# Edge lists of a two-layer metaformer: which one-hot stands still and which streams in the histogram products

## Chip, cores and metric

The program runs on one core of a Trainium2 chip. The metric is the device time of one execution in microseconds, lower is better. Five engines work side by side: TensorE (PE in the rows; its weight loads are PEld), VectorE (DVE), ScalarE (ACT), GpSimd (POOL) and SyncE (SP), which here only issues transfers.

## What is computed

The reference is a metaformer of two layers on an input of 8 x 32 x 32 positions with 256 channels (8192 tokens). Each layer has a mixer (attention with a decay mask in layer 0, a 3x3 convolution in layer 1) and a mixture of experts whose gates come from a graph attention over an edge list of 1,048,576 edges:

```python
src = jnp.concatenate([edge_index[0], loops])
dst = jnp.concatenate([edge_index[1], loops])
...
e = jax.nn.leaky_relu(a_src[src] + a_dst[dst], negative_slope=0.2)
...
denom = jax.ops.segment_sum(ee, dst, num_segments=M)
...
agg = jax.ops.segment_sum(msg, dst, num_segments=M)
```

The edge indices are drawn over 65,536 nodes, of which 8192 exist here. An edge whose source lies past the end reads the last node, and an edge whose destination lies past the end is dropped. So many edges into each existing destination have the same source, the last node, and the kernel only has to count these: one count for each of the 8192 destinations. The change lies in that count.

## The kernel before

The kernel is one program of seven stages in a row, each with its own blocks for the engines and a barrier behind it: attention, then for layer 0 the edge lists (`edge_lists`), the edge messages, the gates and the experts, then the convolution, then the same four for layer 1. In each layer `edge_lists` has the chip to itself.

`edge_lists` first reads the edges in eight chunks. VectorE makes a `key` for each: the destination plus one for an edge from the last node that lands on an existing node, else zero. A loop of `n_rounds` rounds (seven with these inputs) then takes the keys out of 32 segments of 256 columns, eight from each segment and round, so that a round has 256 keys in each of the 128 partitions. The head of a round, all on VectorE, is 32 `max` (line 798), 32 `match_replace` (line 802) and five small instructions that split the destinations into `lo`, the low 7 bits, and `hi`, the 6 bits above (lines 805 to 809).

The count is then made by products of one-hots, in eight batches `q` of 32 columns (`HIST` is 32). VectorE writes `one_lo` (line 815; 128 x 32 elements in each partition, bf16) and `one_hi` (line 817; 64 x 32), with the column of the key, `j`, as the innermost axis. TensorE multiplies each column `j` of them (line 749): `one_lo[:, q % 2, :, j]` is the stationary operand with 128 columns, `one_hi[:, q % 2, :, j]` the streamed one with 64, and the product is added in fp32 into `ps`, 128 x 64, which all products of the stage share. Neighbouring elements of either operand lie 32 elements, 64 bytes, apart.

There are two buffers for the one-hots, so batch `q` waits until TensorE has finished batch `q - 2` (`s_hist`), and TensorE waits for each batch (`s_one`). VectorE begins the head of the next round right behind the last one-hots of this one. After the last round TensorE closes the sum with a product of zeros (line 752), VectorE copies `ps` to `count` (line 822), with one partition for each low digit, and goes on with the edges that need their own rows.

Of the kernel before, what the change touches and what calls it, by code (L numbers as in the profile page):

```python
# [6 lines left out]
F32 = mybir.dt.float32  # L7
# [10 lines left out]
P = 128  # L18
TPB = L // P
NT = M // P  # L20
# [640 lines left out]
FAR = 4194304.0  # L661
LOOK = 42

def edge_lists(nc, tag, edges, iota_in, codes, count, edges_left):

# [1 line left out]
    with ExitStack() as ctx:  # L669
        def sb(name, shape, dt=F32):  # L670
            return ctx.enter_context(nc.sbuf_tensor(f"{tag}el_{name}", shape, dt))
# [3 lines left out]
        def sem(name):  # L675
            return semaphores.new(f"{tag}el_s_{name}")
# [16 lines left out]
        iota = sb("iota", [P, P, HIST], BF16)  # L693
        one_lo = sb("one_lo", [P, 2, P, HIST], BF16)
        one_hi = sb("one_hi", [P, 2, NT, HIST], BF16)
        zero = sb("zero", [P, P], BF16)
# [7 lines left out]
        n_all = sb("n_all", [P, 1])  # L704
        blocks = sb("blocks", [P, 1], I32)
        passes = sb("passes", [P, 1], I32)
        ps = ctx.enter_context(nc.psum_tensor(f"{tag}el_ps", [P, NT], F32))
        s_in, s_vec, s_free, s_tot, s_top, s_zero = (
            sem("iota"), sem("vec"), sem("free"), sem("tot"), sem("top"), sem("zero"))
        s_edges = [sem("edges0"), sem("edges1")]  # L710
        s_one, s_hist, s_left, s_loop, s_own, s_all, s_turn = (
            sem(k) for k in ("one", "hist", "left", "loop", "own", "all", "turn_p"))
        NCH = EC // ECH
# [3 lines left out]
        @block.sync  # L717
        def _(sp):
            sp.dma_start(iota[:, :, :], iota_in).then_inc(s_in, 16)
            for c in range(NCH):  # L720
                if c >= 2:
                    sp.wait_ge(s_free, c - 1)
                sp.dma_start(src[:, c % 2, :], edges_v[0, :, ECH * c:ECH * c + ECH]).then_inc(s_edges[c % 2], 16)
                sp.dma_start(dst[:, c % 2, :], edges_v[1, :, ECH * c:ECH * c + ECH]).then_inc(s_edges[c % 2], 16)
# [13 lines left out]
        @block.tensor  # L738
        def _(pe):
            pe.wait_ge(s_zero, 1)  # L740
            pe.matmul(ps[:, :], zero[:, :], zero[:, 0:NT], start=True, stop=False, skip_group_check=True)
            pe.sem_inc(s_hist, 2)
            pe.wait_ge(s_left, 1)
            n_rounds = pe.value_load(rounds[0:1, 0:1], min_val=1, max_val=SEG // 8)
            with pe.Fori(0, n_rounds) as i:
                for q in range(RC // HIST):
                    pe.wait_ge(s_one, i * (RC // HIST) + (q + 1))
                    for j in range(HIST):
                        ins = pe.matmul(ps[:, :], one_lo[:, q % 2, :, j], one_hi[:, q % 2, :, j], start=False, stop=False,  # L749
                                        skip_group_check=True)  # L750
                    ins.then_inc(s_hist, 1)
            pe.matmul(ps[:, :], zero[:, :], zero[:, 0:NT], start=False, stop=True, skip_group_check=True).then_inc(s_loop, 1)

        @block.vector
        def _(dve):
            steps = [0]

            def then(ins):
                steps[0] += 1
                ins.then_inc(s_vec, 1)  # L760
                dve.wait_ge(s_vec, steps[0])
# [33 lines left out]
            with dve.Fori(0, n_rounds) as i:  # L795
                steps[0] = 0
                for g in range(EC // SEG):
                    ins = dve.max(cand[:, 8 * g:8 * g + 8], key[:, SEG * g:SEG * g + SEG])
                then(ins)
                for g in range(EC // SEG):  # L800
                    part_of = key[:, SEG * g:SEG * g + SEG]
                    ins = dve.match_replace(part_of, cand[:, 8 * g:8 * g + 8], part_of, 0.0)
# [16 lines left out]
                dve.sem_clear(s_vec)  # L819
            steps[0] = 0  # L820
            dve.wait_ge(s_loop, 1)
            then(dve.tensor_copy(count[:, :], ps[:, :]))
            n_passes = dve.value_load(passes[0:1, 0:1], min_val=1, max_val=LPASS)
            codef = code[:, :].bitcast(F32)
            then(dve.memset(codes[:, :], 0))
# [2 lines left out]
            with dve.Fori(0, n_passes) as i:  # L828
                steps[0] = 0

                for q in range(LROUNDS):
                    for g in range(EC // LSEG):
                        to = LC * q + 8 * g
                        ins = dve.max(picked[:, to:to + 8], codef[:, LSEG * g:LSEG * g + LSEG])
                    then(ins)
                    for g in range(EC // LSEG):
                        to = LC * q + 8 * g
                        part_of = codef[:, LSEG * g:LSEG * g + LSEG]
                        ins = dve.match_replace(part_of, picked[:, to:to + 8], part_of, 0.0)
# [1039 lines left out]
def build(nc, a, out):  # L1879

    def dram(name, shape):
        return nc.dram_tensor(name, shape, F32).ap()

    x1, x2, x3 = (dram(n, (M, C)) for n in ("x1", "x2", "x3"))
    tT = dram("tT", (NGT, P, KK, GTOK))
    hs_rows = dram("hs_rows", (M, HSW))
    slots = nc.dram_tensor("slots", (P * JT,), I32).ap()
    found = dram("found", (P * JT + 1, ROWW))

    def gated_experts(layer, x_in, x_out):  # L1890
        w = {n: a[f"L{layer}_{n}"] for n in ("w_gat", "att_src", "att_dst", "b_gat", "ln_gamma", "ln_beta",
                                            "w1", "b1", "w2", "b2", "edges")}
        tag = f"l{layer}"
        with ExitStack() as ctx:
            def sb(name, shape, dt=F32):
                return ctx.enter_context(nc.sbuf_tensor(f"{tag}_{name}", shape, dt))

            state = sb("state", [P, NT, SUMW])
            gates = sb("gates", [P, NT, GE])
            with ExitStack() as inner:  # L1900
                codes = inner.enter_context(nc.sbuf_tensor(f"{tag}_codes", [P, CODES], I32))
                count = inner.enter_context(nc.sbuf_tensor(f"{tag}_count", [P, NT], F32))
                left = inner.enter_context(nc.sbuf_tensor(f"{tag}_left", [P, 1], I32))
                edge_lists(nc, tag, w["edges"], a["iota"], codes, count, left)
                edge_messages(nc, tag, x_in, tT, hs_rows, slots, found, codes, count, left, state, w["w_gat"], w["att_src"],
                              w["att_dst"], a["ident"], a["first"], a["above"], (a["part"], a["iota_row"]))
            expert_gates(nc, tag, state, gates, w["b_gat"], w["ln_gamma"], w["ln_beta"])
            experts(nc, tag, x_in, x_out, tT, gates, w["w1"], w["b1"], w["w2"], w["b2"])

    attention_layer(nc, a["x"], x1, a["w_att"], a["qcos"], a["qsin"], a["cos"], a["sin"], a["decay"], a["ln_g"], a["ln_b"],  # L1910
                    a["ident"], a["blk"], a["sel"])
    gated_experts(0, x1, x2)
    conv_layer(nc, x2, x3, a["rhs"], a["ident"])
    gated_experts(1, x3, out)

# [42 lines left out]
```

## Time before, and how the profile is read

| | |
|---|---|
| median of 3 runs | 6413.17 us (6413.01 to 6428.7) |
| profiled execution, its time | 6414.89 us |
| its span, first to last instruction | 6413.2 us |
| mean granted clock of TensorE | 0.769 of full speed |
| PE busy | 3944.3 us (62%) |
| PEld busy | 2382.4 us (37%) |
| DVE busy | 3406.0 us (53%) |
| ACT busy, POOL busy | 1132.3 us (18%), 1101.5 us (17%) |

The busy shares are means over stages with quite different limits, so that none of them tells what the edge lists cost. PE is counted as busy from the start of a matmul's record to the end of its record; records of neighbouring matmuls overlap, so the time from one matmul to the next is shorter than a record. The granted clock is 1.00 at 2.4 GHz and 0.50 at 1.2 GHz.

### The profile page before, as it was taken

To read this page: it belongs to the slowest core of one execution; us is meant where nothing else is said; L and a number is where in the kernel's file an instruction comes from. 1 tells how busy PE (TensorE), PEld (TensorE's weight loads), DVE (VectorE), ACT (ScalarE), POOL (GpSimd) and SP (SyncE) were. 2 spreads that over 40 slices of the span, in tenths; PEclk is the share of its full clock that TensorE was granted. 3 is DMA by queue.
4 is the path that set the end of the run, shared out by engine and by line. 5 is a ranking of instruction groups with operands and counts; after the bars stand their busy time and mean duration, and the time that the engine had idled before them with its cause. 6 is when DMAs were issued, how large, how long until landed. Compare 5 with 4: busy or idle time off the path is not lost. (4 is left out here: it accounts for less than half of the span.)

```text
span 6413.2 us, 58862 instructions
## 1 busy us (share of the span) xinstructions
PE 3944.3 (62%) x20164; PEld 2382.4 (37%) x20164; DVE 3406.0 (53%) x6290; ACT 1132.3 (18%) x1477; POOL 1101.5 (17%) x1099
## 2 busy tenths in 40 slices
PE   6999999905515400299999733255345001998998
PEld 2333333305512300166566423155324000665666
DVE  4666666689987582322222244799974913122222
ACT  3555555500000100011111111000001000211211
POOL 1111111100005575200000000000036663000000
PEclk9999999955558555699999866655576555999999
DMA  2000000010001211100100101200003011001000
GB/s 100 21 21 21 21 21 21 14 66 0 0 0 30 84 8 20 43 23 21 35 23 20 51 26 52 72 0 0 0 16 96 8 20 45 20 23 36 20 23 23
DMA packets 148315, 183.11 MB, mean 29 GB/s; under 512 B 43844, under 2 KB 127684, under 8 KB 144324
## 3 DMA queue, kind: packets, MB, share of 16 engines
q1 hardware_dynamic: 89156, 132.56, 6.1%
q0 software_dynamic: 31744, 22.04, 2.0%
q10 hardware_dynamic: 27264, 26.48, 1.2%
q8 instruction: 96, 1.57, 0.1%
q14 instruction: 55, 0.45, 0.0%
HBM read 124.70 MB, written 56.31 MB: 28 GB/s over the span
## 5 line engine op out<-in xcount | busy, mean ns | idle before, releaser
L370 DVE TENSOR_TENSOR at_pr<-at_ps,at_decay 128x1024 f32<-128x1024 f32 x512 | 603.6, 1216 | 192.8 <-PE at_ps L491 191.7
L298 ACT ACTIVATE at_ab<-at_pr 128x1024 f32<-128x1024 f32 x512 | 537.3, 1055 | 521.2 <-DVE at_pr L370 496.5
L1595 PE MATMUL l0ex_p<-l0ex_tt,l0ex_w 128*128 128x512 f32 x1024 | 468.0, 613 | 178.9 <-DMA l0ex_tt<-tT 178.9
L1595 PE MATMUL l1ex_p<-l1ex_tt,l1ex_w 128*128 128x512 f32 x1024 | 466.2, 611 | 176.9 <-DMA l1ex_tt<-tT 176.9
L1677 DVE SCALAR_TENSOR_TENSOR l0ex_xt<-l0ex_q,l0ex_g,l0ex_xt 128x256 f32<-128x256 f32 x256 | 112.1, 479 | 686.0 <-PE l0ex_q L1608 686.0
L1677 DVE SCALAR_TENSOR_TENSOR l1ex_xt<-l1ex_q,l1ex_g,l1ex_xt 128x256 f32<-128x256 f32 x256 | 112.0, 479 | 684.2 <-PE l1ex_q L1608 684.2
L1608 PE MATMUL l1ex_q<-l1ex_w,l1ex_hid 128*128 128x256 f32 x2048 | 451.2, 379 | 0.0
L1608 PE MATMUL l0ex_q<-l0ex_w,l0ex_hid 128*128 128x256 f32 x2048 | 451.2, 379 | 0.0
L1608 PEld LDWEIGHTS l0ex_q<-l0ex_w,l0ex_hid 128*128 128x128 f32 x2048 | 389.1, 190 | 76.8 <-issue 26.8
L1608 PEld LDWEIGHTS l1ex_q<-l1ex_w,l1ex_hid 128*128 128x128 f32 x2048 | 389.1, 190 | 76.8 <-issue 26.8
L749 PE MATMUL l0el_ps<-l0el_one_hi,l0el_one_lo 128*128 128x64 bf16 x1792 | 221.4, 302 | 282.6 <-DVE l0el_one_hi L817 282.6
L749 PE MATMUL l1el_ps<-l1el_one_hi,l1el_one_lo 128*128 128x64 bf16 x1792 | 221.6, 302 | 282.2 <-DVE l1el_one_hi L817 282.2
L1595 PEld LDWEIGHTS l0ex_p<-l0ex_tt,l0ex_w 128*128 128x128 f32 x1024 | 201.0, 197 | 414.6 <-issue 412.1
L1595 PEld LDWEIGHTS l1ex_p<-l1ex_tt,l1ex_w 128*128 128x128 f32 x1024 | 200.3, 197 | 411.6 <-issue 409.1
L1091 PE MATMUL l0em_psr<-l0em_one,l0em_above 128*128 128x512 bf16 x48 | 19.6, 409 | 529.8 <-DVE l0em_one L1212 529.7
L1091 PE MATMUL l1em_psr<-l1em_one,l1em_above 128*128 128x512 bf16 x48 | 19.4, 403 | 530.0 <-DVE l1em_one L1212 530.0
L491 PE MATMUL at_ps<-at_qr,at_kr 32*128 32x512 f32 x2048 | 317.8, 641 | 22.8 <-DVE at_pr L370 11.7
L749 PEld LDWEIGHTS l0el_ps<-l0el_one_hi,l0el_one_lo 128*128 128x128 bf16 x1792 | 219.6, 148 | 284.3 <-DVE l0el_one_hi L817 284.3
L749 PEld LDWEIGHTS l1el_ps<-l1el_one_hi,l1el_one_lo 128*128 128x128 bf16 x1792 | 219.8, 148 | 283.9 <-DVE l1el_one_hi L817 283.9
L1629 ACT ACTIVATE l0ex_hid<-l0ex_p,l0ex_b 128x512 f32<-128x512 f32 x256 | 176.1, 688 | 729.4 <-PE l0ex_p L1595 729.4
L1629 ACT ACTIVATE l1ex_hid<-l1ex_p,l1ex_b 128x512 f32<-128x512 f32 x256 | 176.0, 688 | 725.8 <-PE l1ex_p L1595 725.8
L522 PE MATMUL at_ps_dn<-at_ab,at_roots 128*32 128x512 f32 x2048 | 276.4, 612 | 0.0
(512 smaller groups left out, 6031.3 us busy)
## 6 DMA issues: line engine op xcount, KB each, us to landing
at_xt<-in_x SPq DMA_DIRECT2D x16, 1024.0 KB, 5.1
x<-at_xt SPq DMA_DIRECT2D x8, 1024.0 KB, 4.3
l0em_xt<-x SPq DMA_DIRECT2D x8, 1024.0 KB, 5.6
tT<-l0em_xnT ACTq DMA_DIRECT2D x8, 1024.0 KB, 6.0
l0ex_xt<-x SPq DMA_DIRECT2D x16, 512.0 KB, 4.6
l0ex_tt<-tT SPq DMA_DIRECT2D x16, 512.0 KB, 5.3
x<-l0ex_xt POOLq DMA_DIRECT2D x16, 512.0 KB, 3.4
cv_xt<-x SPq DMA_DIRECT2D x8, 1024.0 KB, 6.8
```

Of the source, the lines that this page charges most:

```text
L298: act.activation(ab[:, n % 4, :, :], pr[:, n % 4, :, :], ACT.Abs).then_inc(s_a, 1)
L370: dve.tensor_tensor(pr[:, n % 4, :, :], ps[slot("s", n)][:, :, :], decay[:, h:h + 2, first:first + HALF], ALU.mult).then_inc(s_ring[slot(" ...
L491: ins = pe.matmul(ps[slot("s", n)][:, jj, :], kr[rows, hq, P * kb:P * kb + P], qr[rows, hq, HALF * qn:HALF * qn + HALF], start=True, stop= ...
L522: ins = pe.matmul(ps_dn[KD * j:KD * j + KD, :], roots[:, :], ab[:, (2 * u + j // 2) % 4, j % 2, :], start=(kb == 0), stop=(kb == 7), tile_ ...
L749: ins = pe.matmul(ps[:, :], one_lo[:, q % 2, :, j], one_hi[:, q % 2, :, j], start=False, stop=False, skip_group_check=True)
L1091: pe.matmul(ps_r[s][:, :, :].rearrange("p a b -> p (a b)"), above[:, :], one[:, s, :, :].rearrange("p a b -> p (a b)"), start=True, stop=F ...
L1595: ins = pe.matmul(ps1[m][:, :], w1[:, e, k, P * m:P * m + P], tt[:, s, k, :], start=(k == 0), stop=(k == KK - 1))
L1608: ins = pe.matmul(ps2[bank][:, r, :], hid[:, n % 2, m, P * t:P * t + P], w2[:, e, m, :], start=(m == 0), stop=(m == MB - 1))
L1629: act.activation(hid[:, n % 2, m, :], ps1[m][:, :], ACT.Gelu, bias=b1[:, n % GE, m:m + 1]).then_inc(s_act, 1)
L1677: ins = dve.scalar_tensor_tensor(xt[:, s, t, :], ps2[(2 * n + q) % 4][:, r, :], g4[:, s, t, e:e + 1], xt[:, s, t, :], ALU.mult, ALU.add)
```

## The change

The operands of the products change places. `one_hi` (64 columns) becomes the stationary operand, `one_lo` (128 columns) the streamed one, and the sum `ps` is now 64 x 128, one partition for each high digit. Since the later stages want one partition for each low digit, the sum is turned once at the end: VectorE copies it to `by_hi`, TensorE transposes it into a second PSUM tile `ps_c` with the help of an identity, and VectorE copies that to `count`. The identity is loaded by one more transfer of 64 KB behind that of `iota`. The one-hots themselves, their layout, the rounds and the batches stay as they are.

```diff
-        ps = ctx.enter_context(nc.psum_tensor(f"{tag}el_ps", [P, NT], F32))
+        ps = ctx.enter_context(nc.psum_tensor(f"{tag}el_ps", [NT, P], F32))
+        ps_c = ctx.enter_context(nc.psum_tensor(f"{tag}el_pc", [P, NT], F32))
+        by_hi = sb("by_hi", [NT, P])
+        ident = sb("ident", [P, P])
...
             sp.dma_start(iota[:, :, :], iota_in).then_inc(s_in, 16)
+            sp.dma_start(ident[:, :], ident_in).then_inc(s_ident, 16)
...
-            pe.matmul(ps[:, :], zero[:, :], zero[:, 0:NT], start=True, stop=False, skip_group_check=True)
+            pe.matmul(ps[:, :], zero[:, 0:NT], zero[:, :], start=True, stop=False, skip_group_check=True)
...
-                        ins = pe.matmul(ps[:, :], one_lo[:, q % 2, :, j], one_hi[:, q % 2, :, j], start=False, stop=False,
+                        ins = pe.matmul(ps[:, :], one_hi[:, q % 2, :, j], one_lo[:, q % 2, :, j], start=False, stop=False,
                                         skip_group_check=True)
                     ins.then_inc(s_hist, 1)
-            pe.matmul(ps[:, :], zero[:, :], zero[:, 0:NT], start=False, stop=True, skip_group_check=True).then_inc(s_loop, 1)
+            pe.matmul(ps[:, :], zero[:, 0:NT], zero[:, :], start=False, stop=True, skip_group_check=True).then_inc(s_loop, 1)
+            pe.wait_ge(s_ident, 16)
+            pe.wait_ge(s_by_hi, 1)
+            pe.transpose(ps_c[:, :], by_hi[:, :], ident[0:NT, 0:NT]).then_inc(s_turned, 1)
...
             dve.wait_ge(s_loop, 1)
-            then(dve.tensor_copy(count[:, :], ps[:, :]))
+            dve.tensor_copy(by_hi[:, :], ps[:, :]).then_inc(s_by_hi, 1)
+            dve.wait_ge(s_turned, 1)
+            then(dve.tensor_copy(count[:, :], ps_c[:, :]))
```

On TensorE the program's rows for the last batch of a round and the end of the count read so before (in a name, the streamed operand stands first behind the arrow, the stationary one second; `x32` are the 32 columns of a batch):

```order
L749 MATMUL l0el_ps<-l0el_one_hi,l0el_one_lo 128x64 x32
L745 REGISTER_ALU
L745 COMPARE_AND_BRANCH
L752 MATMUL l0el_ps<-l0el_zero 128x64
L669 UNCONDITIONAL_BRANCH
```

and so in the changed kernel:

```order
L754 MATMUL l0el_ps<-l0el_one_lo,l0el_one_hi 64x128 x32
L750 REGISTER_ALU
L750 COMPARE_AND_BRANCH
L757 MATMUL l0el_ps<-l0el_zero 64x128
L760 MATMUL l0el_pc<-l0el_ident,l0el_by_hi 128x64
L669 UNCONDITIONAL_BRANCH
```

The number of products is the same; each now streams 128 columns into 64 partitions, and one transpose stands behind the product of zeros.

On VectorE the end of the last batch and what follows it read so before (`l_count` is the tile `count`):

```order
L815 TENSOR_TENSOR l0el_one_lo<-l0el_iota,l0el_lo 128x4096
L817 TENSOR_TENSOR l0el_one_hi<-l0el_iota,l0el_hi 128x2048
L819 ISA
L795 REGISTER_ALU
L795 COMPARE_AND_BRANCH
L822 COPY l_count<-l0el_ps 128x64
L823 TENSOR_LOAD l0el_passes
```

and so in the changed kernel:

```order
L823 TENSOR_TENSOR l0el_one_lo<-l0el_iota,l0el_lo 128x4096
L825 TENSOR_TENSOR l0el_one_hi<-l0el_iota,l0el_hi 128x2048
L827 ISA
L803 REGISTER_ALU
L803 COMPARE_AND_BRANCH
L830 COPY l0el_by_hi<-l0el_ps 64x128
L832 COPY l_count<-l0el_pc 128x64
L833 TENSOR_LOAD l0el_passes
```

The batches are unchanged here, and one copy more stands ahead of everything that follows the count.

## Rows read from the trace of the kernel before

**Rows 1.** Busy time in a stretch: PE, PEld, DVE, ACT, POOL (count); clock, DMA, GB/s.
```profile
1433.00:1799.00 366.00, 221.28 (x1793) 219.51 (x1792) 335.67 (x717) 0.00 (x0) 0.00 (x0) 0.50 0.00 0
```

**Rows 2.** Timeline of PE, layer 0's products: start us, length us, what, idle before.
```profile
1488.47 31.58 PE L749 MATMUL l0el_ps<-l0el_one_hi,l0el_one_lo 128*128 128x64 bf16 x256 [24.05 <-DVE l0el_one_hi L817]
1544.11 31.66 PE L749 MATMUL l0el_ps<-l0el_one_hi,l0el_one_lo 128*128 128x64 bf16 x256 [24.06 <-DVE l0el_one_hi L817]
...
1766.92 31.60 PE L749 MATMUL l0el_ps<-l0el_one_hi,l0el_one_lo 128*128 128x64 bf16 x256 [24.03 <-DVE l0el_one_hi L817]
1798.34 0.23 PE L752 MATMUL l0el_ps<-l0el_zero 128*128 128x64 bf16 x1
```

**Rows 3.** Timeline of VectorE in one round, from its first one-hots.
```profile
1484.99 2.29 DVE L815 TENSOR_TENSOR l0el_one_lo<-l0el_iota,l0el_lo 128x4096 bf16<-128x4096 bf16 x1
...
1488.33 2.29 DVE L815 TENSOR_TENSOR l0el_one_lo<-l0el_iota,l0el_lo 128x4096 bf16<-128x4096 bf16 x1
...
1492.62 2.29 DVE L815 TENSOR_TENSOR l0el_one_lo<-l0el_iota,l0el_lo 128x4096 bf16<-128x4096 bf16 x1 [0.87 <-PE l0el_ps L749]
...
1512.22 2.29 DVE L815 TENSOR_TENSOR l0el_one_lo<-l0el_iota,l0el_lo 128x4096 bf16<-128x4096 bf16 x1 [0.47 <-PE l0el_ps L749]
...
1515.56 0.75 DVE L798 MAX8 l0el_cand<-l0el_key 128x8 f32<-128x256 f32 x2
```

**Rows 4.** Timeline of VectorE where the next round's one-hots begin.
```profile
1540.62 2.29 DVE L815 TENSOR_TENSOR l0el_one_lo<-l0el_iota,l0el_lo 128x4096 bf16<-128x4096 bf16 x1
```

**Rows 5.** Line 749's records: length ns shortest/median/longest, first and last start; who waited.
```profile
L749 PEld LDWEIGHTS l0el_ps<-l0el_one_hi,l0el_one_lo x1792: 137/148/188, 1432.8 to 1798.1; 128*128 128x128 bf16 x200
L749 PE MATMUL l0el_ps<-l0el_one_hi,l0el_one_lo x1792: 287/303/339, 1432.8 to 1798.2; 128*128 128x64 bf16 x200
...
  DVE l0el_one_lo L815: 23.7, 42
```

**Rows 6.** The same view of line 741, the opening product of zeros, contiguous operands.
```profile
L741 PEld LDWEIGHTS l0el_ps<-l0el_zero x1: 105/105/105, 1294.2 to 1294.2; 128*128 128x128 bf16 x1
L741 PE MATMUL l0el_ps<-l0el_zero x1: 232/232/232, 1294.2 to 1294.2; 128*128 128x64 bf16 x1
```

**Rows 7.** The same view of line 1865, transposes, 3828 to 3834 us (clock 0.50).
```profile
L1865 PE MATMUL cv_pt<-cv_identb,cv_q x15: 286/314/314, 3828.4 to 3833.9; 128*128 128x128 bf16 x15
```

**Rows 8.** Stretches, line 1875 alone, 256 contiguous columns: PE, PEld, clock, DMA, GB/s.
```profile
3742.40:3747.00 4.60, 4.59 (x22) 3.29 (x23) 0.50 0.00 0
3748.00:3776.00 28.00, 28.00 (x259) 25.09 (x257) 1.00 0.12 39
```

**Rows 9.** Timeline of PE, line 1098: four products of 128 contiguous columns.
```profile
2555.50 0.63 PE L1098 MATMUL l0em_pst<-l0em_one,l0em_ones 128*128 128x128 bf16 x4
```

**Rows 10.** The two records views of lines 546 and 530, stationary tiles of 32 and 128 columns.
```profile
L546 PE MATMUL at_ps<-at_pq,at_blk x64: 592/592/1062, 125.1 to 1267.5; 128*32 128x512 f32 x64
L530 PE MATMUL at_ps<-at_xnT,at_wt x512: 592/592/1193, 46.5 to 1203.2; 128*128 128x512 f32 x171
```

**Rows 11.** Timeline of VectorE behind the last product of layer 0.
```profile
1798.61 0.23 DVE L822 COPY l_count<-l0el_ps 128x64 f32<-128x64 f32 x1 [4.49 <-PE l0el_ps L752]
1801.69 6.92 DVE L825 MEMSET l_codes<- 128x8232 int32 x1 [2.85 <-issue]
```

**Rows 12.** The records view of line 1118, fp32 transposes of 128 x 128.
```profile
L1118 PEld LDWEIGHTS l0em_ps<-l0em_ident,l0em_xn x128: 180/230/231, 2068.7 to 2199.7; 128*128 128x128 f32 x128
L1118 PE MATMUL l0em_ps<-l0em_ident,l0em_xn x128: 417/421/477, 2068.7 to 2200.0; 128*128 128x128 f32 x128
```

**Rows 13.** Timeline where the stage begins: SP's issues, VectorE's first instruction.
```profile
1293.97 0.35 SPq L719 DMA_DIRECT2D l0el_iota<-in_iota  x1
...
1294.37 0.42 SPq L723 DMA_DIRECT2D l0el_src<-in_L_edges  x1
...
1302.07 0.69 DVE L768 TENSOR_SCALAR l0el_ib<-l0el_dst 128x1024 int32<-128x1024 int32 x1 [13.67 <-DMA l0el_dst<-in_L_edges]
```

More of the change, by code:

```diff
@@ L662, with edge_lists @@
 LOOK = 42
-def edge_lists(nc, tag, edges, iota_in, codes, count, edges_left):
+def edge_lists(nc, tag, edges, iota_in, ident_in, codes, count, edges_left):
     with ExitStack() as ctx:
@@ L710, in edge_lists @@
         s_edges = [sem("edges0"), sem("edges1")]
+        s_ident, s_by_hi, s_turned = sem("ident"), sem("by_hi"), sem("turned")
         s_one, s_hist, s_left, s_loop, s_own, s_all, s_turn = (
@@ L1903, in gated_experts @@
                 left = inner.enter_context(nc.sbuf_tensor(f"{tag}_left", [P, 1], I32))
-                edge_lists(nc, tag, w["edges"], a["iota"], codes, count, left)
+                edge_lists(nc, tag, w["edges"], a["iota"], a["ident"], codes, count, left)
                 edge_messages(nc, tag, x_in, tT, hs_rows, slots, found, codes, count, left, state, w["w_gat"], w["att_src"],
```

## The prediction

> **What bounds the kernel now.** The stages run one behind the other, so only the stage of the edge lists matters, and I read busy time by stretch first. In layer 0's product stretch, 366 us long, VectorE is busy for 335.7 us, TensorE for 221.3, ScalarE and GpSimd not at all, and the granted clock is 0.50, which is 1.2 GHz, throughout [rows 1]. Layer 1 shows the same stretch again, so each time below counts twice.
>
> The timeline of TensorE shows what a round is: 256 products in a burst of 31.6 us, then 24 us idle until VectorE has the first one-hots of the next round, seven times; bursts start 55.64 us apart (1488.47, 1544.11) [rows 2]. VectorE's timeline shows who waits in a round: the first two batches follow at VectorE's own pace of 3.34 us (1484.99 to 1488.33), and from the third on each waits about half a microsecond for TensorE; from the third to the eighth, 1492.62 to 1512.22, they are 3.92 us apart [rows 3]. That is TensorE's pace, T = 3.92 us a batch, **122.5 ns a product**. These waits come to 23.7 us in 42 places [rows 5]. Behind the eighth pair of one-hots (1515.56) stands the head of the next round, 25.06 us (to 1540.62) [rows 3, 4], over which TensorE's last two batches disappear.
>
> So a round has a TensorE part and a VectorE part. The eighth batch may be written when the sixth is multiplied, 6T after the burst's start; then come 3.34 us of one-hots, 25.06 of head and 3.49 until the next burst starts (1540.62 to 1544.11) [rows 2 to 4]. The sum, 6 x 3.92 + 31.9 = 55.4, is the measured 55.64 to within 0.3 us. The last round ends with 8T instead. **A layer therefore holds 6 x 6T + 8T = 44T, both layers 88T**, as long as T is above VectorE's 3.34 us and 2T is below the 28 us between the eighth pair's start and the next pair's.
>
> **What a product costs, and after the change.** The number of products, batches and one-hots stays. The streamed operand grows from 64 to 128 columns, the stationary one shrinks from 128 to 64; both still step 64 bytes from column to column. The question is what the 122.5 ns are. With contiguous operands at the same clock, 22 products of 256 columns took 4.59 us, 209 ns each or 0.82 ns a column [rows 8], and four of 128 columns took 0.63 us, which with a last record of 314 ns [rows 7] leaves 105 ns from one to the next [rows 9]. Their loads of 128 columns are hidden. At that rate 64 columns would take 53 ns; the kernel needs 122.5, so something about the strided operands costs more than twice that.
>
> The records tell which. A contiguous product of 64 columns lasts 232 ns [rows 6], one of 128 columns at least 286 [rows 7], and the strided one of 64 columns at least 287 [rows 5]: it lasts as long as twice its columns would. Its load is longer by 32 to 43 ns (137 shortest and 148 median against 105) [rows 5, 6], less than the 69 ns by which a product's spacing exceeds 53. So I take the streaming as what sets the pace: 64 strided columns occupy the array like 128 contiguous ones, 105 ns, and some 17 ns are added by the next load that reads beside it, which is also what the median record (303) has over the shortest (287) [rows 5].
>
> After the change 128 strided columns then stream like 256 contiguous ones: **209 ns [rows 8] at least, 245 ns at most** if all of the 122.5 doubles. The load of 64 strided columns lies beside it: it can hardly need less than 53 ns (0.82 a column) or more than 105, both below 209. It may disturb for as long as now or twice as long, 17 or 34 ns: 226 to 243. I take **235 ns**. That the stationary tile is narrower costs nothing by itself: with 32 columns the median record is 592 ns, as with 128 [rows 10].
>
> A rule speaks against the change too: the Trainium skill, page SBUF — State Buffer, section Door 1, says that SBUF is read in lines of 16 bytes and that an access to a new line each time pays a penalty, without a price. Here every element of both operands is in another line. The trace agrees, with 122.5 ns for 64 columns; by the rule, doubling the streamed elements pays it twice as often.
>
> **The sum.** 235 - 122.5 = 112.5 ns, 3.60 us a batch, T = 7.52 us. 88 x 3.60 = **317 us**. The conditions hold: 7.52 is above 3.34, 2T = 15.0 is below 28. VectorE has nothing to do instead: its waits grow by 3.6 us in 42 places, from 23.7 to about 175 us a layer. With 209 ns the sum is 88 x 2.77 = 244, with 245 it is 345.
>
> **The turn.** It lies on the path, once a layer, since VectorE goes on only behind `count`. One copy is added: 0.23 us for 64 elements a partition [rows 11], 128 not over 0.46; I take 0.3. The fp32 transpose of half the size of those of 128 x 128, which have 230 ns of load and 421 of product [rows 12], takes between 0.3 and 0.65 us, say 0.55. Two more handovers at 0.04 us (1798.34 + 0.23 to 1798.61) [rows 2, 11] and 64 more columns in the product of zeros, 0.05. In all 1.0 us. The pause of 2.85 us for a register behind the copy [rows 11] stays.
>
> **The transfer.** SP issues the identity behind `iota` and ahead of the first edges: one issue, 0.42 us [rows 13], delays the edges for which VectorE waits until 1302.07 [rows 13], its 64 KB a little more or nothing; 0.3 to 0.7, I take 0.5. Everything behind is chained to that start. Turn and transfer together: 2 x 1.5 = 3 us.
>
> In all +320 us on the profiled execution's own 6414.9 us (1.7 above its span and 1.7 above the median of the three runs): 6735, or **6733 us** against the median.
>
> **Rivals.**
>
> *The load sets the pace (faster).* If reading 128 strided columns into the array is what takes 122.5 ns and the streaming runs at its contiguous rate, the change halves the load to 61 ns, and 128 streamed columns at 105 ns [rows 9] become the bound: T = 3.36, almost VectorE's 3.34. 88 x 0.56 = 49 us less, 3 for turn and transfer back: 6367 us. For it: a load does read more elements than a product, and its record grew. Against it: the product's record grew by 55 ns, where only the load's should have, and contiguous loads are hidden. It is decided at 121.4 ns a product after the change, where the gain pays for the 3 us. 
>
> *The clock rises (no change).* A burst becomes nearly twice as long, 60 us. If TensorE were granted 2.4 GHz in it, as it was in the convolution's burst, where 259 products in 28.0 us (108 ns each) followed on 22 at the low clock [rows 8], and strided reads went along, 235 would be 117.5: T = 3.76, 88 x 0.16 = 14 us less, with the 3 us 6402. Against it: the clock stays at 0.50 throughout, in bursts of 31.6 us without a gap [rows 1, 2].
>
> *The load shows (slower still).* If the load of 64 strided columns is not hidden, up to 105 ns come on top of 235: 340 ns, 88 x 6.96 = 612 us, 7029 with the rest. Against it: now twice as many columns are loaded and the records leave at most 17 ns for them. For it: the narrower tile may be loaded in another way. The Trainium skill, page TensorE: Matmul & The Clock Gate, section Weight-path perf modes, names one: the fast load of bf16 weights needs all 128 columns. No row here has a bf16 load of 64.
>
> **Chances.** The forecast's mechanism, 209 to 245 ns with the load hidden: 0.83. Load sets the pace: 0.08. Clock rises: 0.03. Load shows: 0.06. The range of the first by its own bounds is 6413 + 247 to 6413 + 348, 6660 to 6761. I give **6650 to 6820**: downward for a smaller turn and a little less than 209, upward to 265 ns, a load that shows in part. That leaves out the two cheap rivals and the dear end of the last, a little under 2 in 10. A measurement of this kernel can tell about 0.3%, 19 us, from no change. Faster by more than that 0.09, within 0.04, slower 0.87.
>
> **What would show it.** In the profile after, the timeline of TensorE should have bursts of about 60 us (256 x 235 ns) at clock 0.50, started 77 us apart (6 x 7.52 + 31.9), with 17 us idle between them; VectorE's waits for TensorE about 175 us a layer; the shortest record of a product some 105 ns above 287; the load's records below the spacing; between the product of zeros and the clearing of `codes` about 1 us more; VectorE's first instruction half a microsecond later after the stage's first issue. The prediction is wrong if bursts shorten to 27 us and VectorE's waits vanish (load), if the clock is 1.00 in them, or if the spacing passes 265 ns.

## The result, and the profile after

The changed kernel takes 6692.74 us (median of 8 runs, 6683.97 to 6698.62) against 6414.71 us of the kernel before (8 runs), a ratio of 1.0429 (95% interval 1.0418 to 1.0441). It is 278 us slower; 320 were forecast, in a range of 6650 to 6820 us.

The profiled execution has a span of 6695.4 us, 282.2 more than before. From the issue of `iota` to the clearing of `codes` layer 0 takes 507.72 us before (1293.97 to 1801.69 [rows 13, 11]) and 647.97 after (1301.02 to 1948.99, below), 140.25 us more; the same stretch of layer 1 grew by 140.05. All other stages together differ by 1.9 us, so the time went where the change is.

The busy time of a stretch that holds the first burst of products, PE, PEld, DVE, ACT, POOL with counts, then clock, DMA share and GB/s (before: [rows 1]):

```profile
1440.00:1497.00 57.00, 56.97 (x256) 49.02 (x256) 34.54 (x48) 0.00 (x0) 0.00 (x0) 0.50 0.00 1
```

and the timeline of TensorE (before: [rows 2]):

```profile
1514.76 56.99 PE L754 MATMUL l0el_ps<-l0el_one_lo,l0el_one_hi 128*64 128x128 bf16 x256 [17.73 <-DVE l0el_one_hi L825]
1589.48 56.99 PE L754 MATMUL l0el_ps<-l0el_one_lo,l0el_one_hi 128*64 128x128 bf16 x256 [17.73 <-DVE l0el_one_hi L825]
...
1888.38 56.99 PE L754 MATMUL l0el_ps<-l0el_one_lo,l0el_one_hi 128*64 128x128 bf16 x256 [17.73 <-DVE l0el_one_hi L825]
1945.19 0.28 PE L757 MATMUL l0el_ps<-l0el_zero 128*64 128x128 bf16 x1
1945.94 0.34 PE L760 MATMUL l0el_pc<-l0el_ident,l0el_by_hi 64*128 64x64 f32 x1 [0.47 <-DVE l0el_by_hi L830]
```

The reader is to see bursts of 57.0 us where there were 31.6, at the same granted clock of 0.50, and started 74.72 us apart instead of 55.64. The transpose at the end is one short row. VectorE's timeline has the pace of the batches (before: [rows 3]):

```profile
1522.13 2.29 DVE L823 TENSOR_TENSOR l0el_one_lo<-l0el_iota,l0el_lo 128x4096 bf16<-128x4096 bf16 x1 [4.10 <-PE l0el_ps L754]
...
1557.60 2.29 DVE L823 TENSOR_TENSOR l0el_one_lo<-l0el_iota,l0el_lo 128x4096 bf16<-128x4096 bf16 x1 [3.67 <-PE l0el_ps L754]
```

These are the third and the eighth batch of a round, 35.47 us apart: T = 7.09 us a batch, 222 ns a product. The records, and who waited for them (before: [rows 5]):

```profile
L754 PEld LDWEIGHTS l0el_ps<-l0el_one_lo,l0el_one_hi x1792: 187/193/203, 1440.0 to 1944.8; 128*64 128x64 bf16 x200
L754 PE MATMUL l0el_ps<-l0el_one_lo,l0el_one_hi x1792: 393/398/472, 1440.0 to 1945.0; 128*64 128x128 bf16 x200
...
  DVE l0el_one_lo L823: 157.0, 42
```

The shortest record of a product grew by 106 ns, from 287 to 393, the load's records (193 ns) stay below the spacing of 222, and VectorE's waits grew from 23.7 to 157.0 us. The end of the count on VectorE (before: [rows 11]):

```profile
1945.52 0.28 DVE L830 COPY l0el_by_hi<-l0el_ps 64x128 f32<-64x128 f32 x1 [10.87 <-PE l0el_ps L757]
1946.32 0.23 DVE L832 COPY l_count<-l0el_pc 128x64 f32<-128x64 f32 x1 [0.52 <-PE l0el_pc L760]
1948.99 6.92 DVE L835 MEMSET l_codes<- 128x8232 int32 x1 [2.44 <-issue]
```

and the issues of SP where the stage begins (before: [rows 13]):

```profile
1301.02 0.35 SPq L723 DMA_DIRECT2D l0el_iota<-in_iota  x1
1301.42 0.42 SPq L724 DMA_DIRECT2D l0el_ident<-in_ident  x1
1301.89 0.42 SPq L728 DMA_DIRECT2D l0el_src<-in_L_edges  x1
```

From the product of zeros to the clearing of `codes` it is 3.80 us (1945.19 to 1948.99) against 3.35 [rows 2, 11], 0.45 more; from the issue of `iota` to the first product 139.01 (to 1440.03) against 138.82 (1293.97 to 1432.79), 0.19 more. The rows of the first products, before and after:

```profile
1432.79 31.64 PE L749 MATMUL l0el_ps<-l0el_one_hi,l0el_one_lo 128*128 128x64 bf16 x256 [138.32 <-DVE l0el_one_hi L817]
1440.03 56.99 PE L754 MATMUL l0el_ps<-l0el_one_lo,l0el_one_hi 128*64 128x128 bf16 x256 [138.43 <-DVE l0el_one_hi L825]
```

### The profile page after: what moved, and what is told of

The parts are those of the page before. It is cut to its first block and busy times, and to the rows that moved or that the text cites. A ratio compares the mean times of both kernels' runs of the same rounds, so it can differ in the third digit from the quotient of the medians.

```text
span 6695.4 us, 58872 instructions
## 1 busy us (share of the span) xinstructions
PE 4301.4 (64%) x20166; PEld 2626.7 (39%) x20166; DVE 3406.8 (51%) x6292; ACT 1132.0 (17%) x1477; POOL 1100.3 (16%) x1099
## 5 line engine op out<-in xcount | busy, mean ns | idle before, releaser
L754 PE MATMUL l0el_ps<-l0el_one_lo,l0el_one_hi 128*64 128x128 bf16 x1792 | 398.9, 398 | 244.8 <-DVE l0el_one_hi L825 244.8
L754 PE MATMUL l1el_ps<-l1el_one_lo,l1el_one_hi 128*64 128x128 bf16 x1792 | 398.9, 398 | 244.0 <-DVE l1el_one_hi L825 244.0
L754 PEld LDWEIGHTS l0el_ps<-l0el_one_lo,l0el_one_hi 128*64 128x64 bf16 x1792 | 343.1, 192 | 300.4 <-DVE l0el_one_hi L825 247.5
L754 PEld LDWEIGHTS l1el_ps<-l1el_one_lo,l1el_one_hi 128*64 128x64 bf16 x1792 | 343.1, 192 | 299.6 <-DVE l1el_one_hi L825 246.7
```

Of the source, the lines that this page charges most:

```text
L754: ins = pe.matmul(ps[:, :], one_hi[:, q % 2, :, j], one_lo[:, q % 2, :, j], start=False, stop=False, skip_group_check=True)
```

## Experiments

The theory (A): the step of 64 bytes between the streamed elements sets the pace, and the change doubles the elements that pay it. The rival (B): loading the strided stationary operand sets the pace. The table has all eleven runs. e1 to e4 and e11 multiply other elements of the one-hots, so their counts are not the ones wanted; the number and the sizes of the instructions stay. The stretch is that of layer 0 from the first product to the closing product of zeros, which the other stages cannot disturb; it is 365.55 us in the kernel before and 505.16 after. The spacing is the usual time from one product's start to the next within a batch, from the trace; where two are given, the first is at the granted clock of 0.50, the second at 1.00. Times of one execution are marked (1); the others are medians of several rounds with the ratio to the kernel before on the same chip.

| run | edit | spacing, ns | stretch, us | time, us |
|---|---|---|---|---|
| e1 | after, stream contiguous | 110 to 112 | 351.72 | 6389.98 (1) |
| e2 | after, load contiguous | 217 | 497.71 | 6680.0 (1) |
| e3 | before, stream contiguous | 60 to 63 | 335.94 | 6343.66 (1) |
| e4 | before, load contiguous | 110 | 350.09 | 6377.41 (1) |
| e5 | before, columns in another order | 110 | 350.81 | 6380.6, ratio 0.9946 (0.9929 to 0.9962) |
| e6 | before, elements 16 bytes apart | 122 | 363.77 | 6405.21, ratio 0.9986 (0.9976 to 0.9996) |
| e7 | before, elements 8 bytes apart | 62 | 335.88 | 6344.0, ratio 0.989 (0.9874 to 0.9907) |
| e8 | after, elements 8 bytes apart | 118 | 358.43 | 6395.34, ratio 0.9967 (0.9955 to 0.998) |
| e9 | after, elements 4 bytes apart | 107, 57 | 445.51 | 6579.27, ratio 1.0268 (1.0251 to 1.0285) |
| e10 | after, columns in another order | 217 | 498.19 | 6685.04 (1) |
| e11 | after, both contiguous | 107, 56 | 338.66 | 6359.53 (1) |

The kernel before took 6410.42 us beside e1 to e4, 6416.4 beside e5 to e8 and 6412.41 beside e9 to e11.

### Which operand's step sets the pace: e1 to e4

```diff
 e1, on the changed kernel
-  pe.matmul(ps[:, :], one_hi[:, q % 2, :, j], one_lo[:, q % 2, :, j], ...
+  pe.matmul(ps[:, :], one_hi[:, q % 2, :, j], one_lo[:, q % 2, 4 * j:4 * j + 4, :].rearrange("p a b -> p (a b)"), ...
 e2, on the changed kernel
+  pe.matmul(ps[:, :], one_hi[:, q % 2, 2 * j:2 * j + 2, :].rearrange("p a b -> p (a b)"), one_lo[:, q % 2, :, j], ...
 e3, on the kernel before
+  pe.matmul(ps[:, :], one_lo[:, q % 2, :, j], one_hi[:, q % 2, 2 * j:2 * j + 2, :].rearrange("p a b -> p (a b)"), ...
 e4, on the kernel before
+  pe.matmul(ps[:, :], one_lo[:, q % 2, 4 * j:4 * j + 4, :].rearrange("p a b -> p (a b)"), one_hi[:, q % 2, :, j], ...
```

Expected of e1: 

> The changed kernel, but each product streams 128 neighbouring elements of the same one-hot tile instead of 128 elements 64 bytes apart, so that the counts, and with them the output, are not the reference's; the 64 loaded columns keep their step, and the number and sizes of all instructions stay. Theory A (the step of the streamed operand sets the pace, two half-speed cycles a column): spacing falls from 222 to about 107 ns a product, bursts from 57.0 to about 27.5 us, the time to about 6375 us. Theory B (loading strided columns sets the pace, streaming is at its contiguous rate): spacing stays at 222 ns, time about 6693 us. In between, 107 to 130 ns, if the load of 64 strided columns shows once the stream no longer covers it.

Expected of e2: 

> The changed kernel, but each product loads 64 neighbouring elements of the one-hot tile as stationary operand instead of 64 elements 64 bytes apart (the counts are not the reference's); the 128 streamed columns keep their step. Theory A: the pace stays that of the strided stream, 209 to 217 ns a product against 222, since only the disturbance by the strided load goes: bursts 54 to 56 us, time about 6670 us. Theory B: the load falls to its contiguous rate and the spacing to about 107 ns, time about 6375 us.

Expected of e3: 

> The kernel before, but each product streams 64 neighbouring elements instead of 64 elements 64 bytes apart (the counts are not the reference's); the 128 loaded columns keep their step. Theory A: spacing within a batch falls from 122.5 ns to 53 to 80 ns (53 for the contiguous stream, up to 80 if the strided load of 128 columns shows), VectorE becomes the bound with 3.34 us a batch and its waits for TensorE vanish: time about 6360 us. Theory B: spacing stays at 122 ns and the time at 6413 us.

Expected of e4: 

> The kernel before, but each product loads 128 neighbouring elements as stationary operand instead of 128 elements 64 bytes apart (the counts are not the reference's); the 64 streamed columns keep their step. Theory A: the stream of 64 strided columns stays the pace and only the disturbance goes: 107 to 110 ns a product against 122.5, T = 3.42 to 3.52 us, time 6370 to 6380 us. Theory B: spacing falls to 53 to 60 ns, VectorE is the bound, time about 6360 us.

One burst of TensorE's timeline in e1:

```profile
1491.74 29.11 PE L754 MATMUL l0el_ps<-l0el_one_lo,l0el_one_hi 128*64 128x128 bf16 x256 [24.65 <-DVE l0el_one_hi L825]
```

in e2:

```profile
1511.03 55.65 PE L754 MATMUL l0el_ps<-l0el_one_lo,l0el_one_hi 128*64 128x128 bf16 x256 [18.05 <-DVE l0el_one_hi L825]
```

one batch of e3:

```profile
1434.81 2.18 PE L749 MATMUL l0el_ps<-l0el_one_hi,l0el_one_lo 128*128 128x64 bf16 x32 [1.18 <-DVE l0el_one_hi L817]
```

and one burst of e4:

```profile
1489.78 28.86 PE L749 MATMUL l0el_ps<-l0el_one_hi,l0el_one_lo 128*128 128x64 bf16 x256 [24.71 <-DVE l0el_one_hi L817]
```

Taking the step from the stream halves the burst in both kernels (57.0 to 29.1; 31.6 to separate batches of 2.18 us, between which TensorE now waits for VectorE). Taking it from the load takes off only 1.3 and 2.7 us. Theory A holds in both, and B falls. e1 came out in its third case, 107 to 130 ns: with the stream contiguous the load shows. What the load adds to the stream is seen in e2 and e4 by its absence: 222 - 217 = 5 ns a product after the change, 122.5 - 110 = 12.5 ns before it.

Two stretches of e1, products alone, show something more (PE, PEld, clock, DMA, GB/s):

```profile
1491.80:1494.80 3.00, 3.00 (x28) 3.00 (x28) 0.53 0.00 0
1496.00:1520.00 24.00, 24.00 (x214) 23.66 (x214) 1.00 0.00 0
```

The granted clock rises to 1.00 here, which it never did with the strided stream, and yet the products do not get faster: 3.00 us / 28 is 107 ns, 24.00 / 214 is 112. Such a count is good to a few ns only, since the stretch cuts a product at either end; the starts in the trace lie 111 ns apart at 0.50 and 110 at 1.00 (medians). Something else than the array has become the bound, and e11 was made to say what.

### Whether the load disturbs by where it reads: e5 and e10

In the trace of before every eighth product is followed by its neighbour after 110 ns, the others after 120 to 127; eight bf16 columns make 16 bytes.

```diff
-                    for j in range(HIST):
+                    for j in [8 * (n % 4) + n // 4 for n in range(HIST)]:
```

Expected of e5: 

> The kernel before with the 32 products of a batch in the order of columns 0, 8, 16, 24, 1, 9, ... instead of 0, 1, 2, ...; the sum is the same. In the trace of before the spacing is 110 ns where the next product's load begins in another 16-byte line than the running stream (every eighth product), 122 to 127 elsewhere. If the disturbance comes from load and stream touching the same lines' offsets at a time: all spacings 110 ns, T = 3.52 us, time lower by 88 x 0.4 = 35 us, about 6378 us. If any strided load disturbs and the eighth product is special for another reason: spacing stays at 122 ns, time 6413 us.

Expected of e10: 

> The changed kernel with the products of a batch in the order of columns 0, 8, 16, 24, 1, 9, ...; the sum is the same. The load of the next product then never begins in the line offset that the running stream reads. Spacing 217 ns everywhere against 222 (217 at every eighth product now): bursts 55.7 us, time 88 x 0.17 = 15 us lower, about 6678 us. If the disturbance is something else here: 222 ns, 6693 us.

The records of e5 (shortest, median, longest):

```profile
L749 PE MATMUL l0el_ps<-l0el_one_hi,l0el_one_lo x1792: 287/287/323, 1436.7 to 1787.4; 128*128 128x64 bf16 x200
```

and a burst of e10:

```profile
1508.71 55.72 PE L754 MATMUL l0el_ps<-l0el_one_lo,l0el_one_hi 128*64 128x128 bf16 x256 [18.05 <-DVE l0el_one_hi L825]
```

The median record fell from 303 to the shortest, 287, and the spacing is 110 and 217 ns nearly throughout (in e5 the first spacing of a batch is longer, 120 ns by the median). With a step of 64 bytes an operand stays in the same 16 bytes of every 64. The load slows the stream where it reads in the same part of the step as the stream; the other order of the same columns avoids it at no cost. It is worth 36 us in the kernel before. With a step of 16 bytes (e6, below), where both operands pass through all parts, the spacing is 122 ns at every product, the eighth included; what coincides there was not taken apart.

### Which step is dear: e6 to e9

The one-hots are laid out in runs of `RUN` columns, so that neighbouring elements of an operand are 2 x `RUN` bytes apart; nothing is left out.

```diff
-        one_lo = sb("one_lo", [P, 2, P, HIST], BF16)
+        one_lo = sb("one_lo", [P, 2, HIST // RUN, P, RUN], BF16)
...
-                    dve.tensor_tensor(one_lo[:, q % 2, :, :], iota[:, :, :],
-                                      lo[:, cols].unsqueeze(1).to_broadcast([P, P, HIST]), ALU.is_equal)
+                    dve.tensor_tensor(one_lo[:, q % 2, :, :, :],
+                                      iota[:, :, 0:RUN].unsqueeze(1).to_broadcast([P, HIST // RUN, P, RUN]),
+                                      lo_q.to_broadcast([P, HIST // RUN, P, RUN]), ALU.is_equal)
...
-                        ins = pe.matmul(ps[:, :], one_lo[:, q % 2, :, j], one_hi[:, q % 2, :, j], start=False, stop=False,
+                        ins = pe.matmul(ps[:, :], one_lo[:, q % 2, j // RUN, :, j % RUN], one_hi[:, q % 2, j // RUN, :, j % RUN], start=False, stop=False,
```

`one_hi` is treated likewise; `lo_q` is the batch of `lo` as runs. RUN is 8 in e6, 4 in e7 and e8, 2 in e9; e8 and e9 start from the changed kernel.

Expected of e6: 

> The kernel before with the one-hots laid out in runs of 8 columns: neighbouring elements of an operand lie 16 bytes apart instead of 64. If each access to a new line of 16 bytes costs a second cycle (the Trainium skill, SBUF - State Buffer, says that such accesses pay a penalty), 16 bytes are as dear as 64: spacing 107 to 125 ns, time 6370 to 6415 us. If it is the distance (a collision of elements 64 bytes apart), the spacing falls to 53 to 65 ns and the time to about 6345 us. Both hold if VectorE's one-hots keep their 2.29 and 1.22 us; each 0.1 us more a batch costs 11 us.

Expected of e7: 

> The same with runs of 4 columns: 8 bytes apart, two elements to a line of 16 bytes. By the rule of lines: full rate, spacing 53 to 65 ns, VectorE the bound, about 6345 us if its one-hots keep their 2.29 and 1.22 us. If any step other than one element costs a second cycle: 107 to 125 ns, 6370 to 6415 us.

Expected of e8: 

> The changed kernel with runs of 4 columns, 8 bytes apart. By the rule of lines: 128 columns stream at their contiguous rate, 107 ns at the low clock, or less if the clock rises in the bursts as it did with a contiguous stream (then the load of 64 columns, 53 ns at its contiguous rate, no longer sets the pace either): T at most 3.42 us, about 6350 to 6375 us, within 30 us of the kernel before's order with the same layout. So the change itself would cost little once the step is cheap. If any step costs a second cycle: 217 to 222 ns, about 6693 us.

Expected of e9: 

> The changed kernel with runs of 2 columns: neighbouring elements 4 bytes apart, four to a line of 16 bytes. So far 64 and 16 bytes cost 1.67 ns an element and 8 bytes about 0.9, with the clock at 1.00 in most of the burst for 8 bytes. If a reader gets one line of 16 bytes every 1.67 ns whatever TensorE's clock: 128 elements are 32 lines, 53 ns, so 107 ns a product where the clock is 0.50 (the array's own rate) and 56 to 70 ns where it is 1.00; VectorE becomes the bound in most batches, about 6350 us. If a step other than one element costs 0.83 ns an element at least: spacing stays at 107 to 118 ns, about 6370 to 6395 us.

A burst of e6, with 16 bytes, and its records (shortest, median, longest):

```profile
1488.25 31.28 PE L750 MATMUL l0el_ps<-l0el_one_hi,l0el_one_lo 128*128 128x64 bf16 x256 [24.15 <-DVE l0el_one_hi L821]
...
L750 PE MATMUL l0el_ps<-l0el_one_hi,l0el_one_lo x1792: 293/302/326, 1432.8 to 1796.5; 128*128 128x64 bf16 x200
```

a batch of e7, with 8 bytes:

```profile
1440.45 2.17 PE L750 MATMUL l0el_ps<-l0el_one_hi,l0el_one_lo 128*128 128x64 bf16 x32 [1.18 <-DVE l0el_one_hi L821]
```

and VectorE's timeline there, two batches on end:

```profile
1488.73 2.28 DVE L818 TENSOR_TENSOR l0el_one_lo<-l0el_iota,l0el_lo 128x4096 bf16<-128x4096 bf16 x1
1490.93 1.22 DVE L821 TENSOR_TENSOR l0el_one_hi<-l0el_iota,l0el_hi 128x2048 bf16<-128x2048 bf16 x1
1492.07 2.29 DVE L818 TENSOR_TENSOR l0el_one_lo<-l0el_iota,l0el_lo 128x4096 bf16<-128x4096 bf16 x1
```

Sixteen bytes are as dear as 64 (31.28 against 31.6 us a burst), 8 bytes halve the spacing. So the rule of the Trainium skill, page SBUF — State Buffer, section Door 1, holds in this form: an element in a line of 16 bytes of its own is dear, and two to a line cost no more than neighbouring elements at the clock of 0.50 (62 ns in e7, 60 to 63 with the contiguous stream of e3). VectorE writes the new layout as fast as the old one, waits for nothing any more and is the bound with 3.34 us a batch (1488.73 to 1492.07). **e7 is the fastest version that computes the counts: 6344.0 us, 0.989 of the kernel before**, with the operands as they were before the change.

With the change, 8 bytes do not suffice. Two stretches of e8, products alone (PE, PEld, clock, DMA, GB/s):

```profile
1492.20:1495.50 3.30, 3.30 (x29) 3.30 (x30) 0.50 0.00 0
1498.00:1522.00 24.00, 24.00 (x207) 23.85 (x205) 1.00 0.00 0
```

The clock rises, and the spacing stays: the starts in the trace lie 118 ns apart at 0.50 and at 1.00 (medians), above the 107 that was expected at most. So T is 3.77 us instead of 3.42 or less, still above VectorE's 3.34, and the time of 6395 us lies outside the expected 6350 to 6375, 51 us above e7 instead of within 30. Two elements to a line are thus not enough where the clock is 1.00, whichever of the two operands holds the products up; both step by 8 bytes here, and no run took them apart. In e9, with 4 bytes, the spacing does follow the clock, as two whole batches show (the same columns, with DVE, ACT and POOL between):

```profile
1434.10:1437.60 3.50, 3.50 (x32) 3.30 (x32) 3.50 (x2) 0.00 (x0) 0.00 (x0) 0.50 0.02 5
1460.60:1462.50 1.90, 1.90 (x32) 1.80 (x32) 1.90 (x1) 0.00 (x0) 0.00 (x0) 1.00 0.00 0
```

The spacing there is 107 ns at 0.50 and 57 at 1.00, as expected. The time was not: 6579 us against 6350. The records of VectorE's `one_lo` say why:

```profile
L826 DVE TENSOR_TENSOR l0el_one_lo<-l0el_iota,l0el_lo x56: 3576/3630/3674, 1428.6 to 1870.9; 128x4096 bf16<-128x4096 bf16 x56
```

With runs of two columns it takes 3.63 us (median) in place of 2.29, and `one_hi` 1.85 in place of 1.22, so that a batch takes VectorE 5.3 us, 2.0 more, in each of 112 batches; the expectation overlooked this. The layout has to suit both engines; of the runs tried, four columns is the shortest that VectorE writes at full rate.

### What held e1 at the full clock: e11

```diff
+  pe.matmul(ps[:, :], one_hi[:, q % 2, 2 * j:2 * j + 2, :].rearrange("p a b -> p (a b)"), one_lo[:, q % 2, 4 * j:4 * j + 4, :].rearrange("p a b -> p (a b)"), ...
```

Expected: 

> The changed kernel with both operands read as neighbouring elements of the one-hot tiles (the counts are not the reference's). With the stream alone contiguous the clock was 1.00 in most of the burst and the spacing still 111 ns. If that was the load of 64 columns 64 bytes apart (64 x 1.67 = 107 ns): spacing now 107 ns at clock 0.50 and about 56 ns at 1.00, VectorE the bound there, about 6350 us. If the stream or a fixed cost of a product was the bound: spacing stays at 107 to 111 ns, about 6390 us.

Two stretches of e11:

```profile
1436.40:1440.00 3.60, 3.60 (x35) 3.60 (x36) 3.27 (x2) 0.00 (x0) 0.00 (x0) 0.52 0.02 5
1443.60:1445.50 1.90, 1.90 (x32) 1.73 (x32) 1.90 (x1) 0.00 (x0) 0.00 (x0) 1.00 0.00 0
```

With the load contiguous too, the spacing goes from 107 ns to 56 when the clock rises. So at the clock of 1.00 the step of the load was the bound in e1: 110 ns for 64 columns 64 bytes apart, 1.72 ns a column. At 0.50 the contiguous stream takes 107 ns by itself, as e11 shows, so e1's 111 there does not tell the load's own time. The expectations above reckon with 1.67 ns (107 / 64); the spacings give 1.70 to 1.72 (217 / 128, 110 / 64).

## Why the prediction was right

**What the 122.5 ns are.** "64 strided columns occupy the array like 128 contiguous ones" holds. The step of the streamed operand costs twice the contiguous time at the low clock in both kernels: the spacing without disturbance is 110 ns for 64 columns (e4, e5) and 217 for 128 (e2, e10), against 107 for 128 contiguous ones (e11), and the spacing of both falls to about half without it (e1, e3). The load, the first rival, does not set the pace (e2, e4). It is hidden after the change too, so the third rival's price was not paid. Its reason is borne out all the same, which the forecast had only as a doubt: the narrower tile is loaded more slowly than the wide one. With a contiguous stream and the step of 64 bytes left to the load, 128 loaded columns allowed a spacing of 60 to 63 ns (e3), 64 loaded columns 110 (e1, clock 1.00). That is a little above the forecast's upper bound of 105 for them, and only the long stream covers it.

**The size.** 235 ns were 209 for the stream and 26 for the load that runs beside it, between 17 and 34. The runs give 217 and 5, so two terms were mis-sized, in opposite directions. The stream's 209 came from counting 22 products in 4.59 us of line 1875 [rows 8]; the starts of these products lie 213 ns apart in the trace, and the strided stream takes 4 more. The larger error is the disturbance: it adds 5 ns (222 against 217 in e2 and e10), less than the 12.5 of before (122.5 against 110 in e4 and e5), which the working took for 17. That the forecast is out by 13 ns and not by 21 is luck. Why the load of 64 columns disturbs less than that of 128 was not taken apart; e5 and e10 show only where it does. With 222 ns, T is 7.09 us and the sum 88 x 3.17 = 279 us in place of 317.

**The formula.** 44T a layer is right: 44 x 3.17 = 139.5 us, and the stretch from the first product to the product of zeros grew from 365.55 to 505.16, by 139.61.

**Turn and transfer.** 0.45 and 0.19 us a layer instead of 1.0 and 0.5, together 1.3 us in place of 3. The two copies took 0.28 and 0.23 us as reckoned; the pause for the register behind them became shorter, from 2.85 to 2.44 us.

**The clock.** It stayed at 0.50 throughout the bursts, as assumed; the second rival did not come about. Its price, half the time for the strided products, is doubtful: where the clock did rise with a step left in an operand, the spacing stayed, at 110 ns in e1 (the load's step of 64 bytes) and at 118 in e8 (8 bytes in both). No run had a stream with a step of 64 bytes at 1.00.

279 + 1.3 = 280.3 us is what both layers lost in the profiled execution (140.25 + 140.05); the medians differ by 278.0.

## What to carry to other kernels

Before you exchange the operands of a product, look at how each is read: columns and clock did not give the time of these products, whose streamed operand steps by 16 bytes or more, and the operand with more elements was then the wrong one to stream. A layout in which two neighbouring elements of an operand share 16 bytes gained 72 us here with the operands left as they were, and cut the price of the exchange from 278 us to 51 (e8 against e7); it pays as long as the engine that writes it keeps its rate. If the layout must stay, try another order of the products: keeping the next load out of the part of the step that the stream reads gave 36 us for one edited line.

## What the runs showed of the hardware

Streamed columns 64 bytes apart cost 1.7 ns each at 1.2 GHz (110 / 64, 217 / 128), and a tile of 64 loaded columns with that step the same at 2.4 GHz (e1: 110 ns). With 8 bytes in both operands a product of 128 streamed and 64 loaded columns took 118 ns at 1.2 and at 2.4 GHz alike (e8), where contiguous ones went from 107 to 56 (e11). So the step's cost did not follow TensorE's clock where a run had both levels. A supply of one line of 16 bytes every 1.7 ns for the stream, and for a load of 64 columns, would look like this, but no run measured it by itself, and e8's 118 ns are more than the 109 that it would give. For a load of 128 columns it is ruled out: 128 columns 64 bytes apart were loaded every 60 to 63 ns in e3.

The granted clock differed between the runs as well. It stayed at 0.50 through bursts of 57.0 us of strided products without a gap, and was at 1.00 for most of the bursts of about 30 us with 128 streamed columns that were contiguous (e1) or 8 bytes apart (e8). With 64 streamed columns, contiguous (e3) or 8 bytes apart (e7), it stayed at 0.50; there TensorE waited 1.18 us behind each 2.18 us of products. What decides between the two levels was not tested.

The two readers of TensorE are not independent. With a step of 64 bytes in both, a load that reads in the same 16 bytes of the step as the stream delays the stream, by 12.5 ns a product with 128 loaded columns and by 5 with 64 (means, in which every eighth product has no delay); e5 and e10, which only change the order of the columns, have none of it, apart from some first products of a batch.
